# Four attention layers on eight cores: new task costs and one more resource in the planner that sets every engine's order, and mask rows moved to the end of a head's rows

## The chip, the cores and the metric

The kernel runs on eight cores of one Trainium2 chip. Each core computes two of the 16 sequences and exchanges nothing with the others. The metric is the device time of the slowest core in microseconds, as the median of several runs.

## The reference

For a sequence `x` (256 x 128) and a context (1601 x 128) four layers follow each other. All attention has 16 heads of 8 columns.

```
L0: sa = mha(x, x);         x = ln(x + sa)
    ca = mha(x, ctx);       x = ln(x + ca)
    x  = ln(x + relu(x W1 + b1) W2 + b2)
L1: x += causal_attention(ln(x)) ; x += attention(ln(x), ctx)
    x += relu(ln(x) W1 + b1) W2 + b2
L2: scores = scores * m - (1 - m) * 1e10      (m: mask over the context)
    x = ln(x + attention(x, ctx) wo + bo)
L3: q = elu(x); k = elu(ctx); kv = k^T ctx
    x = ln(x + (q kv) / (q . sum(k) + 1e-6))
```

The inputs' biases and scales make some scores large, so the softmax takes the true maximum of each row off, and scores are computed to float32 precision from bfloat16 parts.

## The kernel before, in words

A core has two sequences, called batches 0 and 1, and works on both at once so that one fills the other's waits. A `Job(p, b)` is one attention: p = 0 self and 1 cross of L0, 2 causal self and 3 cross of L1, 4 masked cross of L2; L3 is a few tasks behind it. Below, J41 stands for `Job(4, 1)`.

**One attention.** Queries and keys are split into three bfloat16 parts. For each head a column block of `kx` holds 48 rows of key parts, three rows of ones that meet the query's negative maximum, and three rows of a mask; two heads share a block of 128 partitions, each in one half of 64. Before, rows 0 to 2 of a half are the ones, 3 to 5 the mask (zeros where a job has none), 6 to 53 the keys (`PART_ROWS`, `ALL_ROWS`), and every product contracts over 54 rows. A job has four quads of four heads. For a quad, TensorE computes the scores a first time for the maxima (`mx`, L1085), VectorE reduces them (L1378; L1388 joins the parts), GpSimd splits the maxima into parts (`nm`, L1603 to 1610), TensorE transposes them (`mt`, L1113) and ScalarE writes them into the query's rows (L1218). Then TensorE computes the scores again, transposed (`st`, L1006), ScalarE takes the exponential (L1199), and TensorE multiplies with the values (`pv`, L1024).

**What feeds it.** Queries, keys and values are projected by L1035, L1062 and L1067; a head's parts are put in their rows by a product with a selection matrix, the arrangement (`qr`, L1046, copied out by ScalarE at L1254). A cross job's keys are projected in four chunks (c0 to c3), split by GpSimd (L884 to 891), stored to DRAM (`kstore`, L857) and read back with heads in rows (`kspread`, L1562, and L1567 for the mask rows). For J40 and J41 the split also multiplies by the mask, which is loaded into the tile `phi` (L939).

**One context buffer.** `ctx_n` holds one context at a time, transposed (`load_ctx`, issued by SP at L929, the first one by ScalarE at L1202) or plain for L3 (`load_ctxn`, L946 and L948). The next context may be requested when the last value projection has read the old one. L3's keys are elu of the plain context: GpSimd L1630 (`phik1`), ScalarE's exponential L1308 (`phik2`), VectorE L1482 (`phik3`), then TensorE L1161.

**What sets the order.** The order of all tasks is fixed in Python, before the kernel is built. `make_plan()` (L334) repeatedly picks a task: `stages()` (L155) says which engines a task goes through and for how long by the planner's numbers, `free` says when each engine is free by them, `urgency()` (L265) ranks the tasks that could start, and `takes()` and `gives()` hold single buffers such as `ctx`. Each engine then runs its tasks in the plan's order and waits on semaphores; nothing overtakes. The banks for projections, maxima and transposes are a ring of three, filled in the same order. The planner's numbers are therefore no times, but they decide what stands in front of a wait. `LATER` (L248) shifts batch 1's first job, `BATCH_LEAD` and `SELF_LEAD` favour batch 0 and the self attentions.

**Set-up.** VectorE writes the constant rows (L1323 zeros in six rows, L1325 ones in three), SP's `clear` tasks spread them over `kx` (L949 to 953), and ScalarE requests the first context. J10, the first cross job of batch 0, is `FIRST_CROSS`.

The number of tasks and the arithmetic are the same in the two kernels, but for the rows that a product contracts over.

## Time and profile before

| what | us |
|---|---|
| median of three runs | 781.22 |
| the three runs | 774.96, 781.22, 782.77 |
| the profiled execution | 775.63 |
| its span, slowest core (core 0) | 773.8 |
| spans of the eight cores | 761.9 to 773.8 |

The span goes from the first to the last instruction of the slowest core; the execution has 1.83 us around it. All rows below come from that one execution. TensorE, VectorE, ScalarE and GpSimd (PE, DVE, ACT and POOL in the rows) run beside each other; PEld is TensorE's loading of weights, and SPq, ACTq and POOLq are the rows in which an engine issues a transfer.

### The profile page before, as it was taken

To read this page: it belongs to the slowest core of one execution; us is meant where nothing else is said; L and a number is where in the kernel's file an instruction comes from. 1 tells how busy PE (TensorE), PEld (TensorE's weight loads), DVE (VectorE), ACT (ScalarE), POOL (GpSimd) and SP (SyncE) were. 2 spreads that over 40 slices of the span, in tenths; PEclk is the share of its full clock that TensorE was granted. 3 is DMA by queue.
4 is the path that set the end of the run, shared out by engine and by line. 5 is a ranking of instruction groups with operands and counts; after the bars stand their busy time and mean duration, and the time that the engine had idled before them with its cause. 6 is when DMAs were issued, how large, how long until landed. Compare 5 with 4: busy or idle time off the path is not lost.

```text
span 773.8 us, 15941 instructions; the slowest of 8 cores (761.9 to 773.8 us)
## 1 busy us (share of the span) xinstructions
PE 645.2 (83%) x6316; PEld 293.4 (38%) x6316; DVE 527.1 (68%) x1007; ACT 478.5 (62%) x639; POOL 164.0 (21%) x343
## 2 busy tenths in 40 slices
PE   4697779999989998897999893888995989989882
PEld 3353523333434334453533341333352543333321
DVE  5566368888866785858678672478973478888804
ACT  2377524788758477673777674376874637767670
POOL 2154410633125100101002521450022200000000
PEclk9899955999998999987999997898998878997885
DMA  5124999004743000280001039330084100000000
GB/s 102 41 66 127 140 292 135 2 3 129 95 77 129 1 3 1 42 130 2 1 2 44 1 128 154 67 129 2 1 110 69 44 1 2 1 3 8 2 1 7
DMA packets 12672, 44.33 MB, mean 57 GB/s; under 512 B 1218, under 2 KB 6340, under 8 KB 12470
## 3 DMA queue, kind: packets, MB, share of 16 engines
q0 software_dynamic: 5440, 29.84, 20.1%
q1 hardware_dynamic: 6872, 12.53, 6.8%
q8 instruction: 50, 0.82, 0.5%
q10 hardware_dynamic: 288, 0.95, 0.4%
q14 instruction: 22, 0.18, 0.1%
HBM read 27.67 MB, written 15.04 MB: 55 GB/s over the span
## 4 chain that ended last, share of the span: by engine, by line
PE 59%; DVE 13%; ACT 10%; DMA 10%; issue 5%; POOL 1%; ACTq 0%; SPq 0%; POOLq 0%; DVEq 0%
PE out_bank L1024 20%; PE work L1085 11%; PE score L1006 9%; DVE part_max L1378 8%; PE work L1046 5%; DMA ctx_n<-in_ctxT_dram 5%; ACT probs L1199 4%; DMA kx<-k_parts 3%; ACT qx L1218 2%; PE work L1067 2%; PE work L1062 2%; DMA ctx_n<-in_ctx_dram 2%; ACT qx L1254 2%; PE work L1099 1%; PE work L1161 1%
## 5 line engine op out<-in xcount | busy, mean ns | idle before, releaser
L1378 DVE TENSOR_REDUCE part_max<-work 128x1 f32<-128x512 f32 x576 | 364.3, 683 | 97.7 <-PE work L1085 94.8
L1199 ACT ACTIVATE probs<-score 128x1024 f32<-128x1024 f32 (+1 forms) x344 | 334.5, 1023 | 78.8 <-PE score L1006 69.6
L1085 PE MATMUL work<-kx,qx 54*128 54x512 bf16 (+2 forms) x896 | 191.4, 353 | 41.0 <-DVE part_max L1378 18.6
L1024 PE MATMUL out_bank<-probs,vx 128*9 128x256 f32 (+1 forms) x2752 | 193.4, 396 | 5.0 <-ACT probs L1199 4.3
L1006 PE MATMUL score<-qx,kx 54*128 54x256 bf16 (+1 forms) x1376 | 140.7, 289 | 9.5 <-ACT probs L1199 6.8
L1085 PEld LDWEIGHTS work<-kx,qx 54*128 54x128 bf16 x896 | 52.1, 95 | 176.0 <-issue 87.0
L1024 PEld LDWEIGHTS out_bank<-probs,vx 128*9 128x9 f32 (+1 forms) x2752 | 59.0, 91 | 87.3 <-issue 49.2
L1006 PEld LDWEIGHTS score<-qx,kx 54*128 54x128 bf16 (+1 forms) x1376 | 63.6, 100 | 67.9 <-ACT probs L1199 28.3
L1218 ACT CAST qx<-work 3x512 bf16<-3x512 f32 x80 | 46.0, 575 | 45.3 <-PE work L1113 44.0
L1603 POOL CAST max_part<-neg_max 128x8 bf16<-128x8 f32 x40 | 8.1, 202 | 286.8 <-DVE neg_max L1388 222.5
L1046 PE MATMUL work<-q_part,pick_q 128*128 128x256 bf16 x240 | 42.1, 326 | 13.5 <-DVE q_part L1397 5.6
L1381 DVE TENSOR_REDUCE neg_max<-work 128x2 f32<-128x512 f32 x64 | 41.5, 688 | 16.9 <-PE work L1085 15.1
L1254 ACT ACTIVATE qx<-work,ones_q 128x512 bf16<-128x512 f32 x40 | 27.5, 687 | 37.3 <-PE work L1046 36.5
L1046 PEld LDWEIGHTS work<-q_part,pick_q 128*128 128x128 bf16 x240 | 24.7, 113 | 29.6 <-issue 9.4
L1617 POOL TENSOR_SCALAR var_eps<-mean_var 128x2 f32<-128x2 f32 x16 | 3.6, 223 | 147.9 <-DVE mean_var L1458 147.9
L886 POOL TENSOR_TENSOR k_full<-k_full,k_part 128x400 f32<-128x400 f32 (+1 forms) x24 | 22.8, 952 | 33.0 <-ACT k_part L1279 32.5
L1062 PE MATMUL work<-ctx_n,w_rest 128*128 128x400 f32 (+1 forms) x32 | 17.3, 626 | 14.6 <-DMA ctx_n<-in_ctxT_dram 13.7
L1372 DVE TENSOR_REDUCE part_max<-work 128x4 f32<-128x260 f32 x48 | 18.3, 423 | 10.8 <-PE work L1085 9.5
L1406 DVE TENSOR_SCALAR kx<-work,ones_k 128x512 bf16<-128x512 f32 x16 | 12.0, 749 | 17.4 <-PE work L1046 17.4
L1271 ACT ACTIVATE k_full<-work 128x400 f32<-128x400 f32 (+2 forms) x18 | 8.9, 492 | 22.7 <-PE work L1062 22.2
L1113 PE MATMUL work<-ident_bf,max_part 128*3 128x128 bf16 x320 | 17.4, 235 | 5.5 <-DVE part_max L1378 2.3
L888 POOL TENSOR_TENSOR k_part<-k_full,k_part 128x400 bf16<-128x400 f32 (+1 forms) x24 | 21.4, 894 | 0.8
(144 smaller groups left out, 535.4 us busy)
## 6 DMA issues: line engine op xcount, KB each, us to landing
kx<-k_parts POOLq DMA_DIRECT2D x12, 1200.8 KB, 18.0
k_parts<-k_part POOLq DMA_DIRECT2D x6, 1200.8 KB, 7.5
k_parts<-k_part POOLq DMA_DIRECT2D x6, 800.5 KB, 5.0
ctx_n<-in_ctxT_dram SPq DMA_DIRECT2D x5, 800.5 KB, 9.4
k_parts<-k_part POOLq DMA_DIRECT2D x6, 400.2 KB, 5.6
w_rest<-in_w_rest_dram SPq DMA_DIRECT2D x2, 930.0 KB, 18.5
phi<-in_mask_dram SPq DMA_DIRECT2D x2, 800.5 KB, 15.3
ctx_n<-in_ctx_dram SPq DMA_DIRECT2D x2, 768.0 KB
```

The lines of the kernel that those rows point to most:

```text
L886: ops.tensor_tensor(f, f, part[:, 0, :], ALU.subtract).then_inc(split.sem, 1)
L888: ops.tensor_tensor(part[:, 2, :], f, part[:, 1, :], ALU.subtract).then_inc(split.sem, 1)
L1006: last = nc.tensor.matmul(score[n % 2][0:m, a, x, :], kx[k, j.b][half, pr, 128 * tl:128 * tl + m], qx[j.b][half, pr, :], start=j.p != CAUS ...
L1024: last = nc.tensor.matmul(out_bank[HEAD_SUMS * h4:HEAD_SUMS * h4 + VW, :], vx[k, j.b][0:m, tl, 4 * quad + h4, :], probs[0:m, slot, a, pair ...
L1046: last = nc.tensor.matmul(banks[0][:, SQ * x:SQ * x + SQ], pick[:, 2 * quad + x, c, :, :], src[:, c, :], start=c == 0, stop=c == 2)
L1062: nc.tensor.matmul(banks[0][:, 0:n], wk[j.p], src[:, at:at + n], start=True, stop=True).then_inc(full[0], 1)
L1085: return nc.tensor.matmul(o_, qx[j.b][half, pair, 128 * i:128 * i + 128], kx[k, j.b][half, pair, at:at + n], start=j.p != CAUSAL, stop=sto ...
L1199: nc.scalar.activation(probs[0:m, n % PROB_SLOTS, :, :, :], score[n % 2][0:m], ACT.Exp).then_inc(probs_ready.sem, 1)
L1218: nc.scalar.copy(qx[j.b][HALF * a:HALF * a + 3, 2 * quad:2 * quad + 2, :], bank[HALF * a:HALF * a + 3, :].rearrange("p (h n) -> p h n", h= ...
L1254: nc.scalar.activation(qx[j.b][:, 2 * quad:2 * quad + 2, :].rearrange("p h n -> p (h n)"), bank[:], ACT.Identity, bias=ones_q[:, 0:1]).the ...
L1378: nc.vector.tensor_reduce(part_max[:, slot - 2, h4, i, c:c + 1], s[:], AX_X, ALU.max).then_inc(free, 1)
L1381: nc.vector.tensor_reduce(neg_max[:, slot, :, h4:h4 + 1], s[:].rearrange("q (i n) -> q i n", i=QT), AX_X, ALU.max, negate=True).then_inc(f ...
```

## The change

The head's rows become: ones in 0 to 2, keys in 3 to 50, mask in 51 to 53. Jobs without a mask contract over the first 51 rows only, and the `clear` tasks write three rows of ones instead of six. One memset of VectorE goes.

The planner gets a resource "bus" that all large transfers hold for a time one after the other, and other numbers for the costs of many tasks. `LATER` is 0, the key projections of J10 are ranked first (`KEYS_FIRST`), and the `clear` tasks come in the plan after the request of J10's context. In the changed kernel the lines are six to eight higher: L1068 is the key projection, L1316 the exponential of phi, L1568 the spread of the keys.

```diff
-PART_ROWS = 6
-ALL_ROWS = PART_ROWS + HEAD_ROWS
+MAX_ROWS = 3
+MASK_ROW = MAX_ROWS + HEAD_ROWS
+ALL_ROWS = MASK_ROW + 3
...
     if name == "clear":
-        return [("sp", 2 * DMA_ISSUE), ("dma", 5.0 if cross else DMA_LATENCY)]
+        return [("sp", 2 * DMA_ISSUE), ("bus", 6.0), ("dma", DMA_LATENCY)]
     if name == "load_ctx":
-        return [("act", 2 * DMA_ISSUE), ("dma", 7.0)] if j == FIRST_CROSS else [("sp", DMA_ISSUE), ("dma", 5.0)]
+        return [("act" if j == FIRST_CROSS else "sp", 2 * DMA_ISSUE), ("bus", 5.5), ("dma", DMA_LATENCY)]
...
     if name == "kspread":
-        return [("pool", 1.4), ("dma", 12.0)]
+        return [("pool", 1.4), ("bus", 14.0), ("dma", DMA_LATENCY)]
...
     if name == "mx":
-        return [("pe", 0.7 if j.p == CAUSAL else 0.26), ("dve", 1.28)]
+        return [("pe", 0.8 if j.p == CAUSAL else 0.43), ("dve", 1.3)]
...
-LATER = 1
+LATER = 0
...
+KEYS_FIRST = -4
...
+    if name == "kproj" and j == FIRST_CROSS:
+        return KEYS_FIRST
...
-    free = {e: 0.0 for e in ("pe", "act", "dve", "pool", "sp")}
+    free = {e: 0.0 for e in ("pe", "act", "dve", "pool", "sp", "bus")}
...
-            add("clear", j, after=[("load_x", Job(0, B - 1))])
+            add("clear", j, after=[("load_ctx", FIRST_CROSS)])
...
-                        sp.dma_start(kx[k, j.b][HALF * a:HALF * a + PART_ROWS, :, :],
-                                     const_bf[:, 0:SK].unsqueeze(1).to_broadcast([PART_ROWS, NPAIR, SK])).then_inc(keys_set[j.b], 16)
+                        sp.dma_start(kx[k, j.b][HALF * a:HALF * a + MAX_ROWS, :, :],
+                                     const_bf[:, 0:SK].unsqueeze(1).to_broadcast([MAX_ROWS, NPAIR, SK])).then_inc(keys_set[j.b], 16)
...
+                    rows = ALL_ROWS if masked(j) else MASK_ROW
...
-                            half = slice(HALF * a, HALF * a + ALL_ROWS)
+                            half = slice(HALF * a, HALF * a + rows)
...
-            step(nc.vector.memset(const_rows, 0.0))
-            dve.wait_ge(setup_dve, done[0])
-            step(nc.vector.memset(const_rows[0:3, :], TWO_ONES))
+            step(nc.vector.memset(const_rows, TWO_ONES))
...
-                        nc.gpsimd.dma_start(kx[k, b][HALF * a + PART_ROWS:HALF * a + ALL_ROWS, :, :], by_head(kp_d[k, b], a))\
+                        nc.gpsimd.dma_start(kx[k, b][HALF * a + MAX_ROWS:HALF * a + MASK_ROW, :, :], by_head(kp_d[k, b], a))\
```

SP's own rows stand in the same order in both kernels. Three places of the other engines follow, the kernel before first in each; a row has the line, the operation, what is written from what, the shape and how often it stands there.

TensorE, the last twelve rows up to J41's first key projection (L1062); J31's keys are `kx11`, its queries `qx1`. From the last value projection of J40 to this row there are 17 rows.

```order
L1024 MATMUL out_bank<-probs,vx11 9x256 x8
L1141 MATMUL work2<-ident,ya0 128x128 x2
L1006 MATMUL score0<-qx1,kx11 128x256 x4
L1085 MATMUL work0<-kx11,qx1 128x512
L1085 MATMUL work1<-kx11,qx1 128x512
L1147 MATMUL work2<-yt0,w_rest 128x256 x2
L1006 MATMUL score1<-qx1,kx11 128x256 x4
L1006 MATMUL score0<-qx1,kx11 128x256 x4
L1085 MATMUL work0<-kx11,qx1 128x512
L1085 MATMUL work1<-kx11,qx1 128x512
L1147 MATMUL work2<-yt0,w_rest 128x256 x2
L1062 MATMUL work0<-ctx_n,w_rest 128x400
```

The same place in the changed kernel, where 45 rows stand between the two; the key projection is L1068.

```order
L1052 MATMUL work1<-q_part,pick_q 128x256 x6
L1093 MATMUL work2<-kx11,qx1 128x512
L1093 MATMUL work0<-kx11,qx1 128x512
L1012 MATMUL score1<-qx1,kx11 128x256 x4
L1012 MATMUL score0<-qx1,kx11 128x256 x4
L1093 MATMUL work1<-kx11,qx1 128x512
L1093 MATMUL work2<-kx11,qx1 128x512
L1030 MATMUL out_bank<-probs,vx11 9x256 x8
L1093 MATMUL work0<-kx11,qx1 128x512
L1093 MATMUL work1<-kx11,qx1 128x512
L1012 MATMUL score1<-qx1,kx11 128x256 x4
L1068 MATMUL work2<-ctx_n,w_rest 128x400
```

Before, the first feed-forward layer (L1147) is in front of the key projection. Now the rest of that layer chain, the next query's projection and four arrangements (L1052) are in front of it too, with more of J31's maxima (L1093), scores (L1012) and value products (L1030).

ScalarE, around its exponential of phi for batch 0's L3 (L1308); `x_t1`, `q_full`, `q_part` and `qx1` belong to the next query of batch 1.

```order
L1302 ACTIVATE hid<-work0,w_rest 128x256 x2
L1199 ACTIVATE probs<-score0 128x1024
L1199 ACTIVATE probs<-score1 128x1024
L1302 ACTIVATE hid<-work0,w_rest 128x256 x2
L1199 ACTIVATE probs<-score0 65x1024
L1288 COPY x_t1<-work0 128x256
L1308 ACTIVATE phi<-phi 128x1664
L1243 ACTIVATE q_full<-work1 128x256
L1244 ACTIVATE q_part<-work1 128x256
```

The same place in the changed kernel; the exponential is L1316.

```order
L1296 COPY x_t1<-work0 128x256
L1207 ACTIVATE probs<-score0 65x1024
L1251 ACTIVATE q_full<-work0 128x256
L1252 ACTIVATE q_part<-work0 128x256
L1262 ACTIVATE qx1<-work0,ones_q 128x512
L1226 CAST qx0<-work1 3x512 x2
L1262 ACTIVATE qx1<-work2,ones_q 128x512
L1221 COPY quad_out<-out_bank 128x256
L1207 ACTIVATE probs<-score1 128x1024
L1262 ACTIVATE qx1<-work2,ones_q 128x512
L1316 ACTIVATE phi<-phi 128x1664
```

The copies of the query, three of the four arranged pieces of it, the quad's maxima and its output have moved in front of the exponential.

GpSimd in the first 80 us, at the spread of J10's keys (L1562, `kx10`).

```order
L857 DMA k_parts10<-k_part1 128x1601
L1603 CAST max_part<-neg_max 128x8
L1605 TENSOR_TENSOR max_rest<-neg_max,max_part 128x8
L1608 CAST max_part<-max_rest 128x8
L1610 TENSOR_TENSOR max_part<-max_rest,max_part 128x8
L1617 TENSOR_SCALAR var_eps0<-mean_var0 128x2
L1620 TENSOR_TENSOR rstd0<-var_eps0,half_neg 128x2
L1562 DMA kx10<-k_parts10 48x8x1601 x2
```

The same place in the changed kernel; the spread is L1568.

```order
L862 DMA k_parts10<-k_part1 128x1601
L1609 CAST max_part<-neg_max 128x8
L1611 TENSOR_TENSOR max_rest<-neg_max,max_part 128x8
L1614 CAST max_part<-max_rest 128x8
L1616 TENSOR_TENSOR max_part<-max_rest,max_part 128x8
L1609 CAST max_part<-neg_max 128x8
L1611 TENSOR_TENSOR max_rest<-neg_max,max_part 128x8
L1614 CAST max_part<-max_rest 128x8
L1616 TENSOR_TENSOR max_part<-max_rest,max_part 128x8
L1568 DMA kx10<-k_parts10 48x8x1601 x2
```

The two layer-norm rows (`var_eps0`, `rstd0`) stood in front of the spread and are now behind it, and the spread is row 59 of GpSimd instead of row 69.

## Rows read from the trace of the kernel before

**Rows 1.** The page: its heading and TensorE's busy time.
```profile
span 773.8 us, 15941 instructions; the slowest of 8 cores (761.9 to 773.8 us)
...
PE 645.2 (83%) x6316; PEld 293.4 (38%) x6316; DVE 527.1 (68%) x1007; ACT 478.5 (62%) x639; POOL 164.0 (21%) x343
```

**Rows 2.** Windows of core 0, columns in the first line: stretch, length, engines, clock.
```profile
core 0: us, PE busy (x) PEld busy (x) DVE busy (x) ACT busy (x) POOL busy (x), PEclk, DMA share, GB/s
25.00:96.00 71.00, 56.19 (x504) 31.56 (x504) 39.97 (x79) 43.87 (x71) 30.60 (x65) 0.93 0.44 89
125.00:460.00 335.00, 307.33 (x3120) 136.99 (x3119) 250.43 (x474) 232.99 (x311) 77.94 (x159) 0.94 0.24 49
351.00:372.00 21.00, 15.54 (x104) 8.39 (x94) 14.85 (x36) 6.34 (x14) 2.45 (x7) 0.76 0.01 2
...
475.00:480.00 5.00, 0.00 (x0) 0.00 (x0) 0.00 (x0) 0.00 (x0) 0.00 (x0) 0.50 1.01 206
...
600.00:760.00 160.00, 138.32 (x1440) 60.11 (x1440) 107.71 (x203) 103.67 (x123) 11.14 (x29) 0.84 0.03 7
```

**Rows 3.** The chain that ended last: start, us, step; its context transfers.
```profile
464.91 20.42 DMA ctx_n<-in_ctxT_dram
...
576.84 14.45 DMA ctx_n<-in_ctx_dram
```

**Rows 4.** Timeline, 463 to 502 us: start, length, engine, row, idle before.
```profile
463.57 0.43 PE L1067 MATMUL work<-w_rest,ctx_n 128*65 128x128 f32 x2 [0.18 <-ACTq L1234]
...
464.91 0.33 SPq L929 DMA_DIRECT2D ctx_n<-in_ctxT_dram  x1
...
466.04 0.39 PE L1085 MATMUL work<-kx,qx 54*128 54x512 bf16 x2
...
470.62 1.13 PE L1147 MATMUL work<-yt,w_rest 128*128 128x256 f32 x4 [0.21 <-ACTq L1305]
...
485.46 1.67 PE L1062 MATMUL work<-ctx_n,w_rest 128*128 128x400 f32 x2 [13.71 <-DMA ctx_n<-in_ctxT_dram]
...
492.04 1.03 POOL L884 TENSOR_TENSOR k_full<-k_full,phi 128x400 f32<-128x400 f32 x1 [25.42 <-DMA phi<-in_mask_dram]
...
492.70 1.05 PE L1024 MATMUL out_bank<-probs,vx 128*9 128x256 f32 x16
...
494.01 0.94 PE L1062 MATMUL work<-ctx_n,w_rest 128*128 128x400 f32 x2
...
500.79 0.83 PE L1046 MATMUL work<-q_part,pick_q 128*128 128x256 bf16 x6 [0.63 <-DVE part_max L1378]
```

**Rows 5.** Timeline, 574 to 600 us, columns as in 4.
```profile
574.63 0.43 PE L1067 MATMUL work<-w_rest,ctx_n 128*65 128x128 f32 x2
...
584.72 2.02 PE L1154 MATMUL work<-w_rest,hid 128*128 128x128 f32 x16
...
591.49 4.42 POOL L1630 TENSOR_SCALAR phi<-ctx_n 128x1664 f32<-128x1664 f32 x1 [15.76 <-DVE neg_max L1388]
...
595.95 1.59 ACT L1308 ACTIVATE phi<-phi 128x1664 f32<-128x1664 f32 x1 [6.74 <-POOL phi L1630]
...
598.27 0.61 PE L1085 MATMUL work<-kx,qx 54*128 54x512 bf16 x2 [8.01 <-ACTq L1246]
```

**Rows 6.** Timeline of the start, columns as in 4.
```profile
24.87 0.91 PE L1062 MATMUL work<-ctx_n,w_next 128*128 128x400 f32 x2 [3.48 <-DMA ctx_n<-in_ctxT_dram]
...
72.90 1.38 POOL L1562 DMA_DIRECT2D kx<-k_parts  x2
...
96.17 0.59 PE L1085 MATMUL work<-kx,qx 54*128 54x512 bf16 x3 [2.56 <-DMA kx<-k_parts]
```

**Rows 7.** Groups by form: count, busy us, mean ns, idle before.
```profile
L1006 PE MATMUL score<-qx,kx 54*128 54x256 bf16 x1280 | 130.9, 290 | 9.5 <-ACT probs L1199 6.8 <-ACT qx L1218 2.1
...
L1046 PE MATMUL work<-q_part,pick_q 128*128 128x256 bf16 x240 | 42.1, 326 | 13.5 <-DVE q_part L1397 5.6 <-ACTq L1257 4.0 <-DVE neg_max L1381 2.6
```

**Rows 8.** Transfers, 9 to 13 us: SP's hardware queue, packets, MB, share.
```profile
q1 hardware_dynamic: 60, 0.17, 32.9%
```

**Rows 9.** Cores: span and mean granted clock.
```profile
core 0: 773.8 us, clock 0.888
```

More of the change, by code:

```diff
@@ L161, in stages @@
     if name == "clear":
-        return [("sp", 2 * DMA_ISSUE), ("dma", 5.0 if cross else DMA_LATENCY)]
+        return [("sp", 2 * DMA_ISSUE), ("bus", 6.0), ("dma", DMA_LATENCY)]
     if name == "load_ctx":
-        return [("act", 2 * DMA_ISSUE), ("dma", 7.0)] if j == FIRST_CROSS else [("sp", DMA_ISSUE), ("dma", 5.0)]
+        return [("act" if j == FIRST_CROSS else "sp", 2 * DMA_ISSUE), ("bus", 5.5), ("dma", DMA_LATENCY)]
     if name == "load_rest":
-        return [("sp", 3 * DMA_ISSUE), ("dma", 10.0)]
+        return [("sp", 3 * DMA_ISSUE), ("bus", 14.0), ("dma", DMA_LATENCY)]
     if name == "load_soon":
-        return [("sp", 5 * DMA_ISSUE), ("dma", 4.0)]
+        return [("sp", 5 * DMA_ISSUE), ("bus", 3.0), ("dma", DMA_LATENCY)]
     if name == "load_mask":
@@ L171, in stages @@
     if name == "load_ctxn":
-        return [("sp", 1.3), ("dma", 5.0)]
+        return [("sp", 1.3), ("bus", 5.5), ("dma", DMA_LATENCY)]
     if name == "qproj":
-        return [("pe", 0.5), ("act", 0.6)]
+        return [("pe", 0.6), ("act", 0.9)]
     if name == "kproj":
-        return [("pe", 0.7 if cross else 0.5), ("act", 0.9 if cross else 0.6)]
+        return [("pe", 0.9 if cross else 0.6), ("act", 1.1 if cross else 0.9)]
     if name == "vproj":
-        return [("pe", 0.85), ("dve" if j.p in (0, 1) else "act", 0.6)]
+        return [("pe", 1.1), ("dve" if j.p in (0, 1) else "act", 0.65)]
     if name == "qsplit":
-        return [("dve", 1.8)]
+        return [("dve", 1.35)]
     if name == "ksplit":
-        return [("pool", 1.45 if t[2] in ("part0", "part1") else 0.9)] if cross else [("dve", 0.4)]
+        return [("pool", 1.45 if t[2] in ("part0", "part1") else 0.9)] if cross else [("dve", 0.5)]
     if name == "kstore":
-        return [("pool", 1.0), ("dma", 4.0)]
+        return [("pool", 0.8), ("bus", (6.5, 4.5, 2.5)[t[2]]), ("dma", DMA_LATENCY)]
     if name == "kspread":
-        return [("pool", 1.4), ("dma", 12.0)]
+        return [("pool", 1.4), ("bus", 14.0), ("dma", DMA_LATENCY)]
     if name == "qr":
-        return [("pe", 0.75), ("act", 0.62)]
+        return [("pe", 0.8), ("act", 0.7)]
     if name == "kr":
-        return [("pe", 0.75), ("dve", 0.7)]
+        return [("pe", 0.8), ("dve", 0.76)]
     if name == "mx":
-        return [("pe", 0.7 if j.p == CAUSAL else 0.26), ("dve", 1.28)]
+        return [("pe", 0.8 if j.p == CAUSAL else 0.43), ("dve", 1.3)]
     if name == "mxt":
-        return [("pe", 0.15), ("dve", 0.78)]
+        return [("pe", 0.3), ("dve", 0.78)]
     if name == "nm":
-        return [("dve", 0.25 if cross else 0.02), ("pool", 1.7)]
+        return [("dve", 0.25 if cross else 0.02), ("pool", 1.4)]
     if name == "mt":
@@ L199, in stages @@
     if name == "st":
-        return [("pe", 0.7 if j.p == CAUSAL else 0.28), ("act", 0.99)]
+        return [("pe", 0.7 if j.p == CAUSAL else 0.36), ("act", 0.98)]
     if name == "pv":
-        return [("pe", 0.46 if t[3] == "tail" else 0.92)]
+        return [("pe", 0.6 if t[3] == "tail" else 1.05)]
     if name == "qc":
-        return [("act", 0.35)]
+        return [("act", 0.37)]
     if name in ("tsu0", "tsu1"):
@@ L1081, in _ @@
                                     pe.wait_ge(keys_set[j.b], 2 * 16)
+                    rows = ALL_ROWS if masked(j) else MASK_ROW
                     def max_scores(o_, pair, a, i, at, n, stop=True):
-                        half = slice(HALF * a, HALF * a + ALL_ROWS)
+                        half = slice(HALF * a, HALF * a + rows)
                         return nc.tensor.matmul(o_, qx[j.b][half, pair, 128 * i:128 * i + 128], kx[k, j.b][half, pair, at:at + n],
@@ L1333, in _ @@
                 for r, c in enumerate(order):
-                    at = PART_ROWS + DK * r
+                    at = MAX_ROWS + DK * r
                     step(nc.vector.tensor_copy(pick[:, :, c, :, at:at + DK], by_pair))
-            for ones, at in ((ones_q, 3), (ones_k, 0)):
+            for ones, at in ((ones_q, MASK_ROW), (ones_k, 0)):
                 step(nc.vector.tensor_reduce(ones[:], ident[:].rearrange("q (a n) -> q a n", a=2)[:, :, at:at + 3], XY, ALU.add))
```

6 lines of the change are left out of this document (3 added, 3 removed).

## The prediction, made before the changed kernel was run

> **What bounds the kernel now.** I read the page first: TensorE is busy 645.2 us of the 773.8 of the span, 83%, and no other engine comes near [rows 1]. So the time is TensorE's work plus the stretches in which it stands still, 773.8 - 645.2 = 128.6 us. What to look for next is whether that idle time is spread thin or comes in lumps. The windows say: both. From 125 to 460 us it is thin, 335 - 307.3 = 27.7 us, at a clock of 0.94. From 25 to 96 us it is 14.8 us in 71 [rows 2]. The chain that ended last then shows the lumps, two transfers that nothing covers: 20.42 us of a transposed context and 14.45 us of a plain one [rows 3]. The timeline tells who stands there. TensorE waits 13.71 us at 485.46 for the context of the masked attention of batch 1, before its first key projection L1062, and all engines read 0.00 from 475 to 480 us [rows 2, 4]. ScalarE waits 6.74 us at 595.95 for phi, which GpSimd can begin at 591.49 only, and TensorE 8.01 us behind it [rows 5]. The last wait on a transfer is at the start: 2.56 us at 96.17 for the key rows of the first cross attention [rows 6].
>
> **The masked context, -15 us.** SP requests it at 464.91, 1.3 us after the last value projection of the job before has begun (463.57), and the first key projection starts at 485.46 [rows 4]. Nothing that the change does lands it earlier: it may only be asked when that projection has read the old context, and it still lies beside the spread of batch 0's masked keys. What changes is the work in front of the waiting row. By the order, TensorE had 17 rows between the two, now it has 45, with maxima, scores and value products of batch 1's cross attention of L1 (J31). Their time by single rows: nine pairs of maxima at 0.39, five value products at 1.05, two halves of the first feed-forward layer at 1.13, four head arrangements at 0.83 [rows 4], one second layer at 2.02 [rows 5], nine score blocks of four at 4 x 130.9 / 1280 = 0.41 [rows 7]: 3.5 + 5.25 + 2.26 + 3.32 + 2.02 + 3.7 = 20.1, and some 2 for the short rows left over (an estimate: six, each shorter than an arrangement), so 22 us. The context lands 485.46 - 463.57 = 21.9 us after the same projection. So the wait of 13.71 goes to nearly nothing. With it goes a bit of slow clock: the stretch from 475 to 480 is at 0.50, that is 1.2 GHz, and the projection right behind took 1.67 us against 0.94 for the next one [rows 2, 4]; for this row and its neighbours I count 1.3, which makes 15. Ends: -10, if 4 us of the wait stay because ScalarE or VectorE pace the 45 rows, to -16, if three rows are cured by 0.73 each. What is late next there is the mask: GpSimd's split of the keys waits for it until 492.04 [rows 4], and the maxima split of the quad before, which TensorE needs, now stands ahead of it on GpSimd.
>
> **The plain context, -6 us.** It is asked behind the last value projection (574.63) and travels from 576.84 [rows 3]; phi is ready for ScalarE's exponential at 595.95, and ScalarE had reached it at 595.95 - 6.74 = 589.21 [rows 5]. In the new order ScalarE does the query copies and three of the four query arrangements first, and GpSimd does the next quad's maxima split before phi. TensorE's rows from that projection to the third arrangement are, by the durations just used, 2 x 1.13 + 5 x 0.39 + 4 x 1.05 + 2.02 + 3 x 0.83 + 5 x 0.41 = 15.0, and 2.4 for five short ones (an estimate). 574.63 + 17.4 and a copy of ScalarE give 593, so it waits some 2.8 us in place of 6.74. Of TensorE's 8.01 I let 2 stay, since it has a pair of maxima and scores to do meanwhile. Ends: -2, if the maxima split was the true limit, to -9, if the arrangement at half clock right behind (600 us) is cured too.
>
> **The start, -3 us.** The key projections of the first cross attention move forward (KEYS_FIRST), and its key rows are spread before GpSimd's two layer-norm rows, where they stood behind at 72.90 [rows 6]; ten rows of GpSimd fewer stand ahead of them. The wait of 2.56 goes, and half a microsecond of the first wait below; that makes 3. Against it stands that batch 0's closing chain of the self attention begins ten rows later on TensorE, behind more maxima, scores and three key projections of the next batch. Ends: -10, since 14.8 us of idle time lie in the stretch [rows 2], to +5, since three projections at 0.94 and five blocks at 0.39 [rows 4] come to about that. SP's rows are in the same order as before, so "rows of ones once the context is requested" moves no request; the clear goes out a memset earlier, and it writes three rows instead of six. If half the bytes freed half the transfer engines' time, the context, for which TensorE waits 3.48 us at 24.87 [rows 6], would land up to that much earlier. In the 4 us in which it competes, SP's hardware queue takes 32.9% of the 16 engines' time [rows 8], near 6/16.
>
> The Trainium skill, "DMA: Bandwidth & Descriptors", section "Why a DMA increments its semaphore by 16 and not by 1", says that such a transfer uses as many engines as the largest number up to 16 that divides its slowest dimension, so six rows run on six engines and three rows on three, and each used engine has the same work as before. The trace agrees with its 32.9% [rows 8]. By this rule the context does not land earlier by half the clear, since the three engines still used are as loaded as before; without it the start would be up to 3.5 us shorter and the sum 754.
>
> **The middle, 0.** Measured durations reorder hundreds of rows between 125 and 460 us. The stretch with most to gain or lose is 351 to 372, where a self attention is prepared and ScalarE has 6.34 us of work in 21 [rows 2]. I find no wait there that the new order takes away, and take 0 with ends of -10 (a third of the 27.7 idle us) and +6 (one more lump like this one's 5.5 us of idle TensorE).
>
> **The rows of a matmul, 0.** Unmasked jobs contract over 51 rows instead of 54. A 256-column product with 54 rows takes 290 ns and one with 128 rows 326 [rows 7], so at most 0.5 ns for a row, and 3 rows x 0.5 ns x some 2000 products is 3 us; the slow clock of the second kind explains as much. Ends -3 to 0. VectorE's memset less is hidden by the first weights' load.
>
> **Sum.** 773.8 - 15 - 6 - 3 = 749.8 us of span. The profiled execution took 775.63, 1.83 more than its span, and the median of the runs is 781.22, 5.59 above it: 749.8 + 1.83 + 5.59 = 757.2, so 757 us. By the ends of the terms it is 732 to 780; all of them at one end at once is unlikely, and 745 to 768 is the likeliest case's own range.
>
> **Rivals.**
> 1. The order in the middle gains as well, 10 of the 27.7 us: 747. For it: the costs that the planner uses are now near the trace's rows. Against: that stretch already runs at 92%.
> 2. Only half of the two lumps goes, because transfers land later when the shifted spread, store and request collide: the context has 20.42 us in the chain only because the engines are shared [rows 3]. Then -7.5, -3 and -1 give 769.
> 3. The change does not do what it says: the "bus" is a number in a planner and no resource of the chip, and SP's order is the same. The start then loses 5 and the middle 6, and of the lumps 15 goes: 781 - 15 + 11 = 777.
> 4. Slower, by the clock. The place is the dense part behind 486 us. From 600 to 760 us TensorE is busy 138.3 of 160 us without long stops, at 0.84 [rows 2], while the core's mean is 0.888 [rows 9]. If filling the two lumps leaves no stretch that ends in a restored clock and the whole kernel runs at 0.84, the busy time becomes 645.2 x 0.888 / 0.84 = 682, 37 us more: 794. It decides from the mean at which 24 us are lost: 0.01 costs 645.2 / 0.888 x 0.01 = 7.3 us, so from 0.855. For it: the row just named. Against it: the windows with an idle TensorE are the ones at 0.50, and the densest ones of the middle stand at 0.94 [rows 2].
>
> **Chances.** The forecast 0.54, rival 1 0.10, rival 2 0.14, rival 3 0.11, rival 4 0.11. About 1% is what a measurement of this kernel can tell from no change, here 773 to 789. Forecast and rivals 1 and 2 are faster by more: 0.78; rival 3 is within: 0.11; rival 4 is slower: 0.11. The range is 742 to 778: it leaves out rival 4, the far end of rival 1 and part of rival 3.
>
> **What would show it.** Right, if in the new trace the key projection of the masked job of batch 1 (L1068) waits under 4 us, ScalarE's exponential of phi (L1316) waits 2 to 3 us for GpSimd, the first maxima of the cross attention start near 93 us without a wait for the key rows, and the mean clock is within 0.01 of 0.888. Each lump that is back at its old length refutes its term. The forecast as a whole is wrong if the stretch from 125 us to the masked context is over 6 us longer than before, or if the mean clock is below 0.87.

## The result, and the profile after

The changed kernel takes 730.89 us (median of 4 runs, 729.47 to 732.24) against 780.86 for the kernel before in the same series: a ratio of 0.9377, with a 95% interval of 0.9312 to 0.9442. That is 50 us less; 24 were forecast, and the time lies below the forecast range of 742 to 778. Executions in which four cores show a lower clock and run some per cent longer are left out of every time and ratio below; counted with them, `lumps_off` has the 753.0 and `first_off` the 737.2 us that some expectations quote.

The page of the changed kernel, slowest core (core 1), its heading and TensorE's busy time:

```profile
span 729.7 us, 15941 instructions; the slowest of 8 cores (719.8 to 729.7 us)
...
PE 638.9 (88%) x6316; PEld 291.4 (40%) x6316; DVE 524.5 (72%) x1006; ACT 477.7 (65%) x639; POOL 165.5 (23%) x343
```

TensorE stood still for 128.6 us before [rows 1] and stands for 729.7 - 638.9 = 90.8 now: 38 of the 44 us between the two spans are idle time that went. The rest of the comparison is on core 0, as the rows of before are; this is its heading among the cores:

```profile
core 0: 726.3 us, clock 0.927
```

The timeline around the masked context of batch 1 (start, length, engine, row, idle before and its cause), which answers to [rows 4]:

```profile
467.74 0.27 PE L1073 MATMUL work<-w_rest,ctx_n 128*65 128x128 f32 x1
...
469.17 0.33 SPq L934 DMA_DIRECT2D ctx_n<-in_ctxT_dram  x1
...
489.89 0.94 PE L1068 MATMUL work<-ctx_n,w_rest 128*128 128x400 f32 x2
...
493.30 1.04 POOL L889 TENSOR_TENSOR k_full<-k_full,phi 128x400 f32<-128x400 f32 x1 [13.71 <-DMA phi<-in_mask_dram]
```

The key projection L1068 waits for nothing, where its like waited 13.71 us, and runs at full clock (0.94 us, not 1.67). It starts 22.1 us behind the last value projection, as the sum had it. GpSimd still waits for the mask until 493.30, and nobody waits for GpSimd there.

The plain context, which answers to [rows 5]:

```profile
566.64 4.42 POOL L1636 TENSOR_SCALAR phi<-ctx_n 128x1664 f32<-128x1664 f32 x1 [1.84 <-DMA ctx_n<-in_ctx_dram]
...
571.35 1.59 ACT L1316 ACTIVATE phi<-phi 128x1664 f32<-128x1664 f32 x1
```

GpSimd begins on phi 13.9 us behind the last value projection (552.78 in this trace), not 16.9, and ScalarE comes to its exponential when phi is ready. Its wait of 6.74 us and TensorE's of 8.01 are both gone.

The start, which answers to [rows 6]:

```profile
20.96 0.91 PE L1068 MATMUL work<-ctx_n,w_next 128*128 128x400 f32 x2 [2.89 <-DMA ctx_n<-in_ctxT_dram]
...
60.01 1.31 POOL L1568 DMA_DIRECT2D kx<-k_parts  x2 [0.37 <-issue]
...
97.67 0.39 PE L1093 MATMUL work<-kx,qx 51*128 51x512 bf16 x2
```

The key rows are asked for 12.9 us earlier and no longer waited for, but the first maxima of the cross attention start at 97.67 us, 1.5 later than before. Something else is last there.

Windows of core 0, columns as in [rows 2]:

```profile
125.00:460.00 335.00, 312.27 (x3148) 137.75 (x3148) 255.67 (x483) 235.81 (x316) 78.33 (x159) 0.94 0.22 47
351.00:372.00 21.00, 18.05 (x124) 9.05 (x124) 15.55 (x29) 6.24 (x13) 1.62 (x8) 0.96 0.00 1
580.00:700.00 120.00, 109.48 (x1238) 46.59 (x1241) 96.58 (x181) 88.39 (x103) 11.09 (x29) 0.93 0.03 9
```

The middle is hardly denser: 312.3 us of work in 335 in place of 307.3. The late stretch is the surprise. It has 109.5 us of TensorE's work in 120 (91%) at a clock of 0.93, where 600 to 760 had 86% at 0.84 [rows 2]; 1238 matmuls in 120 us are 10.3 per us, 1440 in 160 were 9.0. VectorE's wait for the maxima, from the lists of waits of this core, fell as well (us in total, times, longest; before and after):

```profile
DVE part_max L1378 <- PE work L1085: 94.8, 128, 6.7
```

```profile
DVE part_max L1384 <- PE work L1093: 71.0, 88, 4.9
```

### The profile page after: what moved, and what is told of

Read it like the earlier page. It is cut to its first block, busy times and chain, and to the rows that moved or that the text cites. A ratio compares the mean times of both kernels' runs of the same rounds, so it can differ in the third digit from the quotient of the medians.

```text
span 729.7 us, 15941 instructions; the slowest of 8 cores (719.8 to 729.7 us)
## 1 busy us (share of the span) xinstructions
PE 638.9 (88%) x6316; PEld 291.4 (40%) x6316; DVE 524.5 (72%) x1006; ACT 477.7 (65%) x639; POOL 165.5 (23%) x343
## 4 chain that ended last, share of the span: by engine, by line
PE 50%; DVE 25%; ACT 13%; issue 7%; DMA 2%; POOL 1%; ACTq 0%; POOLq 0%; DVEq 0%; SPq 0%
DVE part_max L1384 18%; PE out_bank L1030 15%; PE work L1093 10%; ACT probs L1207 6%; PE score L1012 6%; PE work L1052 3%; ACT qx L1226 3%; ACT qx L1262 2%; PE work L1068 2%; PE work L1073 2%; DMA ctx_n<-in_ctxT_dram 2%; PE work L1155 1%; PE score L1006 1%; PE work L1128 1%; PE work L1107 1%
## 5 line engine op out<-in xcount | busy, mean ns | idle before, releaser
L1093 PE MATMUL work<-kx,qx 51*128 51x512 bf16 (+4 forms) x896 | 199.8, 347 | 23.9 <-DVE part_max L1384 9.8
L1030 PE MATMUL out_bank<-probs,vx 128*9 128x256 f32 (+1 forms) x2752 | 191.6, 393 | 8.1 <-ACT probs L1207 4.8
L1012 PE MATMUL score<-qx,kx 51*128 51x256 bf16 (+3 forms) x1376 | 135.2, 283 | 7.6 <-ACT probs L1207 5.8
L1093 PEld LDWEIGHTS work<-kx,qx 51*128 51x128 bf16 (+1 forms) x896 | 55.7, 95 | 163.4 <-issue 71.0
L1030 PEld LDWEIGHTS out_bank<-probs,vx 128*9 128x9 f32 (+1 forms) x2752 | 60.2, 91 | 86.2 <-issue 45.3
L1012 PEld LDWEIGHTS score<-qx,kx 51*128 51x128 bf16 (+3 forms) x1376 | 63.4, 98 | 60.5 <-ACT probs L1207 23.3
L1052 PE MATMUL work<-q_part,pick_q 128*128 128x256 bf16 x240 | 36.7, 296 | 10.7 <-DVE q_part L1403 5.5
L1052 PEld LDWEIGHTS work<-q_part,pick_q 128*128 128x128 bf16 x240 | 22.7, 104 | 24.6 <-ACTq L1265 8.8
L1221 ACT COPY quad_out<-out_bank 128x256 f32<-128x256 f32 x28 | 10.4, 372 | 18.6 <-PE out_bank L1030 17.5
L1435 DVE RECIPROCAL recip<-work 128x16 f32<-128x16 f32 x20 | 5.0, 252 | 23.5 <-PE work L1128 23.4
## 6 DMA issues: line engine op xcount, KB each, us to landing
kx<-k_parts POOLq DMA_DIRECT2D x12, 1200.8 KB, 17.3
k_parts<-k_part POOLq DMA_DIRECT2D x6, 1200.8 KB, 7.1
k_parts<-k_part POOLq DMA_DIRECT2D x6, 800.5 KB, 5.5
ctx_n<-in_ctxT_dram SPq DMA_DIRECT2D x5, 800.5 KB, 7.2
phi<-in_mask_dram SPq DMA_DIRECT2D x2, 800.5 KB, 13.3
```

Of the source, the lines that this page charges most:

```text
L1012: last = nc.tensor.matmul(score[n % 2][0:m, a, x, :], kx[k, j.b][half, pr, 128 * tl:128 * tl + m], qx[j.b][half, pr, :], start=j.p != CAUS ...
L1030: last = nc.tensor.matmul(out_bank[HEAD_SUMS * h4:HEAD_SUMS * h4 + VW, :], vx[k, j.b][0:m, tl, 4 * quad + h4, :], probs[0:m, slot, a, pair ...
L1052: last = nc.tensor.matmul(banks[0][:, SQ * x:SQ * x + SQ], pick[:, 2 * quad + x, c, :, :], src[:, c, :], start=c == 0, stop=c == 2)
L1093: return nc.tensor.matmul(o_, qx[j.b][half, pair, 128 * i:128 * i + 128], kx[k, j.b][half, pair, at:at + n], start=j.p != CAUSAL, stop=sto ...
```

## The experiments

All kernels were timed against the kernel before on the same chip. To read where a run gains, its span is cut where SP requests J41's context, a row that all of them have at one place of SP's order. Means over the eight cores of one profiled execution, in us; "row" is TensorE's row of J40's last value projection, just ahead of that request:

| run | time | ratio, 95% interval | row | to the request | from there |
|---|---|---|---|---|---|
| before | 780.86 | 1 | 923 | 461.1 | 305.9 |
| changed | 730.89 | 0.9377 (0.9312 to 0.9442) | 942 | 466.6 | 257.4 |
| layout | 779.39 | 0.9991 (0.9962 to 1.0019) | 923 | 463.4 | 307.5 |
| plan | 733.84 | 0.9409 (0.9357 to 0.9461) | 942 | 470.3 | 258.6 |
| lumps_off | 752.8 | 0.965 (0.9588 to 0.9712) | 923 | 463.8 | 279.2 |
| lumps_dur | 752.1 | 0.9648 (0.96 to 0.9696) | 945 | 490.3 | 254.6 |
| lumps_rates | 755.8 | 0.97 (0.9653 to 0.9747) | 938 | 484.9 | 264.2 |
| bus_only | 765.43 | 0.984 (0.977 to 0.991) | 930 | 466.1 | 288.0 |
| lumps_back | 752.61 | 0.9662 (0.9614 to 0.9709) | 942 | 469.7 | 277.2 |
| bus_off | 732.44 | 0.9407 (0.9354 to 0.9461) | 919 | 459.3 | 267.5 |
| first_off | 735.99 | 0.9448 (0.941 to 0.9487) | 943 | 471.8 | 257.9 |
| later_on | 750.88 | 0.9635 (0.9595 to 0.9675) | 942 | 487.5 | 257.8 |
| costs_old | 766.08 | 0.9835 (0.98 to 0.987) | 935 | 478.3 | 281.5 |
| dur_later | 738.62 | 0.9498 (0.9426 to 0.957) | 945 | 476.9 | 254.9 |
| off_later | 755.23 | 0.9708 (0.9651 to 0.9766) | 923 | 467.6 | 279.1 |
| later_minus | 746.7 | 0.9599 (0.9544 to 0.9655) | 942 | 484.0 | 257.9 |
| stop | 739.97 | 0.9503 (0.9437 to 0.9568) | 942 | | |
| ctx_first | 762.82 | 0.9765 (0.9729 to 0.9801) | 923 | 462.1 | 294.2 |

A kernel whose request stands 20 rows further back has done some 10 us more by then (an estimate: 45 rows were 22 us), so that much is to be moved from "to the request" to "from there" before two rows of the table are compared. `stop` has the request itself moved.

**Rows or order: `layout` and `plan`.** The change in two halves. `layout` is the kernel before with the new rows (all that hangs on the first diff); `plan` has the costs, the bus, LATER, KEYS_FIRST and the clear's new place (all that hangs on the second), and the old rows.

```diff
-PART_ROWS = 6
-ALL_ROWS = PART_ROWS + HEAD_ROWS
+MAX_ROWS = 3
+MASK_ROW = MAX_ROWS + HEAD_ROWS
+ALL_ROWS = MASK_ROW + 3
```

```diff
-    free = {e: 0.0 for e in ("pe", "act", "dve", "pool", "sp")}
+    free = {e: 0.0 for e in ("pe", "act", "dve", "pool", "sp", "bus")}
```

> The kernel before with the new rows alone (ones, keys, mask; 51 rows in unmasked jobs; the clear writes three rows, one memset less), the planner as before, so that the order on every engine is that of before. Theory 'order' (all of the gain is the new order of the rows): 778 to 783 us, no change. Rival 'rows' (what the forecast lacks, some 20 to 25 us, comes from the shorter products and the smaller clear): 755 to 765 us.

> The new planner alone, with the old rows (54 rows in all products, six rows cleared, two memsets). Theory 'order': 729 to 734 us, as the whole change. Rival 'rows': 750 to 757 us.

The rows do nothing that can be measured; the order has nearly all. The changed kernel is another 3 us faster than `plan`, and the intervals of the two ratios overlap, so no credit is given for that.

**The two stops alone: `lumps_off`.**

```diff
+    if name == "load_ctx" and j == Job(MASKED, 1):
+        return [("sp", DMA_ISSUE), ("dma", 20.0)]
...
     if name == "load_ctxn":
-        return [("sp", 1.3), ("dma", 5.0)]
+        return [("sp", 1.3), ("dma", 14.0)]
```

> The kernel before with two numbers of its planner changed (20.0 in place of 5.0 for the context of J41, 14.0 in place of 5.0 for the plain context): its order is that of before up to TensorE's row 923, and 51 rows instead of 18 stand between the request of J41's context and its first key projection; the rest of the planner is old. Theory 'stops' (a stop of TensorE also costs clock and pace behind it, so that the late part of the kernel gets faster as soon as the two stops are gone): the two stops and some 15 us of the rest go, 736 to 745 us. Rival 'rates' (the late part is faster because the measured costs mix the rows better there, whatever the stops do): only the two stops go, 752 to 760 us.

752.8 us, in the range of 'rates'. Two numbers give 26.7 us from the request on (305.9 to 279.2), near the 21 forecast for the stops, and nothing ahead of it. So the rest of the gain has another source.

**A stop put back: `stop`.**

```diff
                     wait_apart(sp, v_ready.sem, v_ready.at((prev, len(VCHUNK[CROSS]) - 1)))
+                    if j == Job(MASKED, 1):
+                        ahead = [a for a in PLAN[:PLAN.index(("kproj", j, 0))] if a[0] == "st"]
+                        wait_apart(sp, scores_ready.sem, scores_ready.at(ahead[-1][1:]))
```

> The changed kernel with the same order on every engine, but SP holds the request of J41's context until the scores that stand last before J41's first key projection are made; so TensorE must stop at that projection for about a transfer, 8 to 14 us, W in the trace. Theory 'stops': the time grows by W and 4 us or more on top, as the clock behind is lower than in the changed kernel. Rival 'rates': it grows by W within 2 us, 740 to 745 us, and the stretches behind are as fast as without the stop.

TensorE, core 0, at the held request (columns as above):

```profile
489.31 0.38 PE L1015 MATMUL score<-qx,kx 51*128 51x256 bf16 x4
495.72 1.67 PE L1071 MATMUL work<-ctx_n,w_rest 128*128 128x400 f32 x2 [6.03 <-DMA ctx_n<-in_ctxT_dram]
...
499.26 1.54 PE L1033 MATMUL out_bank<-probs,vx 128*9 128x256 f32 x16
500.73 0.39 PE L1096 MATMUL work<-kx,qx 51*128 51x512 bf16 x2
```

The stop W was 6.0 us here and 4.7 to 6.0 on the cores (5.2 in the mean), less than the 8 to 14 expected, since the context, asked over 20 us later, lands in 5.8 us. The time rose by 739.97 - 730.89 = 9.1 us, of which some 2 are there ahead of the stop (J31's context is asked at 216.7 us, in the changed kernel at 214.6; means over the cores). So W costs W and some 2 to 4 us on top, and rows just behind it are slow: the projection takes 1.67 us and the value product 1.54, where 0.94 and 1.05 are usual, and at 500.73 the rows are at their usual 0.39 again. The later part was slowed by 1 us at most: the plain context is asked 9.5 us later than in the changed kernel, and the end comes 10.6 later. Both theories had half of it.

**The costs of the engines: `lumps_dur` and `lumps_rates`.** `lumps_off` with the new costs of all engine tasks, or of a quad's steps only (mx, mxt, nm, mt, st, pv, qc).

```diff
-        return [("pe", 0.7 if j.p == CAUSAL else 0.26), ("dve", 1.28)]
+        return [("pe", 0.8 if j.p == CAUSAL else 0.43), ("dve", 1.3)]
```

> The kernel before with the two numbers of the run before (753.0 us), and all of the change's new costs of TensorE's, ScalarE's, VectorE's and GpSimd's tasks; no bus, no ranking of the first key projections. Theory 'rates' (with the two stops gone, what is left to the changed kernel's 731 us comes from the measured costs, which mix maxima, scores and value products better in the late part): 731 to 740 us, and the late part as fast as in the changed kernel. Rival 'bus' (the bus, its transfer numbers or KEYS_FIRST are what is missing): 748 to 756 us.

> As the run with all new costs, but only those of the four steps of a quad are new (maxima, their transpose and split, scores, value products, the output's copy); the costs of projections, splits and arrangements are old. Theory 'rates': these are the numbers that count, so 731 to 742 us. Rival 'projections' (the costs of projections and arrangements decide): 748 to 756 us.

By the total, the theory missed both times: 752.1 and 755.8 are no better than 752.8 and lie in the rivals' ranges. By the halves it was right behind the request and blind ahead of it. From the request on, all new costs give 254.6 us, as fast as the changed kernel, and the quad's numbers give 264.2. With 22 rows (some 11 us) less to do there than `lumps_off`, the new costs are worth 279.2 - 254.6 - 11 = 14 us (18 if the last 2465 matmuls of either are compared: 272.4 and 254.5). VectorE's wait for the maxima over the whole span falls; `lumps_off` and then `lumps_dur`, core 0:

```profile
DVE part_max L1380 <- PE work L1087: 91.9, 123, 4.6
```

```profile
DVE part_max L1380 <- PE work L1087: 68.3, 91, 4.2
```

Only half of that lies behind the request (39.8 to 27.3 us); the other half lies ahead of it, where these costs lose. The clock says more. Windows near the end, in the same order:

```profile
595.00:715.00 120.00, 105.58 (x1158) 42.21 (x1162) 92.55 (x173) 83.09 (x98) 11.21 (x29) 0.87 0.03 9
```

```profile
600.00:720.00 120.00, 106.36 (x1264) 44.45 (x1264) 92.23 (x173) 91.19 (x107) 12.51 (x29) 0.94 0.04 9
```

TensorE is busy for 88% and 89%, but at 0.94 in place of 0.87 it does 106 more matmuls in the same time. Over the last 2465 matmuls of this core it is busy for 230.6 and 219.1 us and idle for 41.8 and 35.7. So most of the gain is faster rows and not shorter waits. Whether the new order raises the clock by its shorter waits, or the clock shortens the waits, no run separates.

But ahead of the request the new costs lose: 490.3 against 463.8, some 16 us after the rows are allowed for. So in the changed kernel something else must give that back.

**What gives it back: `bus_off`, `first_off`, `later_on`, `costs_old`.** The changed kernel with one part undone each: the transfers' old costs without the bus (and the two numbers of `lumps_off`); no KEYS_FIRST; LATER at 1; the old engine costs (and 20.0 for J41's context). One line of each:

```diff
-        return [("pool", 1.4), ("bus", 14.0), ("dma", DMA_LATENCY)]
+        return [("pool", 1.4), ("dma", 12.0)]
...
-    if name == "kproj" and j == FIRST_CROSS:
-        return KEYS_FIRST
...
-LATER = 0
+LATER = 1
...
-        return [("pe", 0.8 if j.p == CAUSAL else 0.43), ("dve", 1.3)]
+        return [("pe", 0.7 if j.p == CAUSAL else 0.26), ("dve", 1.28)]
```

> The changed kernel without the bus: the transfers have the old costs, but for the two numbers that keep the stops away (20.0 for J41's context, 14.0 for the plain ones); LATER, KEYS_FIRST and the engines' costs are new. The run with all new engine costs and neither bus nor KEYS_FIRST lost some 20 us ahead of 390 us and was as fast as the changed kernel behind. Theory 'bus' (the bus is what keeps the early part from that loss): 748 to 756 us. Rival 'first keys' (LATER and KEYS_FIRST do): 729 to 736 us.

> The changed kernel without KEYS_FIRST, so the first key projections of J10 are ranked as before; all else is new. Theory 'bus': 729 to 737 us. Rival 'first keys': the early part loses 10 to 20 us, 741 to 751 us.

> The changed kernel with LATER at 1 as before, KEYS_FIRST and all else new. Theory 'bus': 729 to 737 us. Rival 'first keys' in the form that LATER is the part that counts: 741 to 751 us.

> The changed kernel with the old costs of the engines' tasks and 20.0 for J41's context, so that the stop there stays away; bus, LATER and KEYS_FIRST are new. Theory 'rates for the late part' (behind the two stops the new costs are worth some 15 us): 743 to 751 us, the loss behind 480 us. Rival: the costs are worth nothing once bus and KEYS_FIRST are there: 729 to 736 us.

`bus_off` lies in its rival's range, `first_off` below its rival's, `later_on` in it. The bus is worth nothing beyond the two numbers (732.44). KEYS_FIRST is worth 5 us and LATER 20, all of it ahead of the request. Without the new costs 35 us are lost, more than the 12 to 20 expected: some 20 behind the request, once its 7 rows less are allowed for, but also 15 ahead of it. LATER at 0 seems good with the new costs and bad with the old.

**LATER and the costs, without the rest: `dur_later`, `off_later`, `later_minus`.** `lumps_dur` and `lumps_off` with LATER at 0, and the changed kernel with LATER at -1.

```diff
-LATER = 1
+LATER = 0
...
-LATER = 0
+LATER = -1
```

> The kernel before with three parts of the change alone: the two numbers that keep the stops away, the new engine costs, and LATER at 0. Neither the bus nor KEYS_FIRST nor the new rows. Theory 'LATER with the costs' (the costs make the late part fast and LATER takes away what they lose ahead of 390 us): 735 to 741 us, as the changed kernel without KEYS_FIRST (737.2). Rival (bus and KEYS_FIRST are needed to keep the early part): 746 to 754 us.

> The kernel before with the two numbers and LATER at 0, its old engine costs kept. Theory 'LATER with the costs' (LATER is worth something with the new costs only): 750 to 768 us, no better than the 753.0 us with LATER at 1. Rival 'LATER alone': 731 to 740 us.

> The changed kernel with LATER at -1, which ranks batch 1's first job higher still. Theory 'phase' (what counts is that batch 1's scores are not used up when its causal attention is prepared near 340 us, for which 0 is enough): within 10 us of 731 us on either side, and a stretch of 340 to 370 us in which ScalarE has at least 10 us of work if it is fast, less than 7 if it is slow. Rival 'more is better': 715 to 725 us.

LATER takes 13.5 us off the new costs (752.1 to 738.6) and nothing off the old (752.8 to 755.2). Two numbers, the costs and LATER bring the time to 738.6, the whole change to 730.9. `later_minus`, at 746.7, refutes "more is better" and also lies outside the 10 us allowed. Windows of core 0 from 340 us on, where batch 1's causal attention is prepared, for the changed kernel, `lumps_dur`, `later_on` and `later_minus` in turn:

```profile
340.00:370.00 30.00, 26.29 (x242) 12.28 (x239) 25.13 (x53) 15.72 (x23) 3.50 (x12) 1.00 0.04 14
```

```profile
340.00:370.00 30.00, 22.09 (x88) 11.51 (x88) 20.41 (x48) 5.42 (x13) 2.66 (x8) 0.60 0.11 28
```

```profile
340.00:370.00 30.00, 24.34 (x113) 10.82 (x113) 23.31 (x49) 5.49 (x12) 3.07 (x11) 0.66 0.00 1
```

```profile
340.00:370.00 30.00, 23.99 (x110) 10.84 (x111) 23.14 (x49) 4.81 (x10) 3.46 (x12) 0.66 0.00 1
```

The three that lost have 5 us of ScalarE's work there and a clock of 0.60 to 0.66; the changed kernel has 15.7 and 1.00, and falls to 0.53 from 370 to 380 us. In `later_on` ScalarE stands idle up to the transposed input of that attention:

```profile
349.69 0.37 ACT L1296 COPY x_t<-work 128x256 f32<-128x256 f32 x1 [17.18 <-PE work L1149]
```

It would be easy to say that LATER at 0 takes this wait away. But `dur_later`, 13.5 us faster than `lumps_dur`, has it too:

```profile
353.13 0.37 ACT L1290 COPY x_t<-work 128x256 f32<-128x256 f32 x1 [17.21 <-PE work L1143]
```

Its clock from 340 to 370 us is 0.63, and `first_off`, with LATER at 0, also waits 17.21 us there, at 0.75. So the wait is not what LATER at 0 removes. With the costs alone LATER's gain is made much earlier: `lumps_dur` asks for J31's context at 242.0 us and `dur_later` at 228.5 (means over the cores, each after 1700 matmuls on core 0), and from there to J41's request they take 248.3 and 248.4. In the changed kernel, against `later_on`, 8 of the 21 us are made by J31's request (214.6 and 222.6) and 13 behind it, where this wait may have its part. What LATER does at the start was not traced.

**Two transfers' old numbers, and the transfers' new ones alone: `lumps_back`, `bus_only`.** The changed kernel with the old numbers for J41's context and the plain one; and with bus and transfer numbers, but the old engine costs, LATER at 1 and no KEYS_FIRST. The edit of the first; that of the second is the last three of the four above.

```diff
+    if name == "load_ctx" and j == Job(MASKED, 1):
+        return [("sp", DMA_ISSUE), ("dma", 5.0)]
...
+    if name == "load_ctxn" and j.b == 0:
+        return [("sp", 1.3), ("dma", 5.0)]
```

> The changed kernel with the old numbers for two transfers only, the context of J41 and the plain context of batch 0 (5.0 each, off the bus): the order is the changed one up to that request, then 23 rows instead of 46 stand ahead of the key projection, and five rows fewer ahead of ScalarE's exponential of phi. Theory 'rates': a stop of about 10 us is back at J41 and costs half as much again, as the held request did (9.1 us for a stop of 5 to 6), the late part stays fast: 743 to 751 us. Rival 'stops' (a stop also slows what is behind it to the end): 755 to 770 us.

> The changed kernel with the bus and the new transfer numbers, but the old costs of the engines' tasks, LATER at 1 and no KEYS_FIRST. 26 rows instead of 46 then stand between the last value projection and J41's first key projection, about 13 us of work against 22 us of transfer. Theory 'rates': a stop of some 9 us is back, the late part is as slow as before: 757 to 768 us. Rival 'bus': 731 to 742 us.

`lumps_back` has its stop back (11.10 us at J41's projection; ScalarE's wait for phi is back as well, at 5.1) and is 22 us slower, twice the stop with the plain context's part included, just above the range given. `bus_only` is in its range for a wrong reason: there is no stop at J41, though only 25 rows stand in front. Its SP and GpSimd rows, core 0:

```profile
464.58 0.33 SPq L932 DMA_DIRECT2D ctx_n<-in_ctxT_dram  x1
...
465.67 1.30 POOL L1566 DMA_DIRECT2D kx<-k_parts  x2 [3.75 <-DMA k_parts<-k_part]
```

and its transfers from 462 to 500 us (KB each, us to landing), against 20.42 us for the context before [rows 3]:

```profile
kx<-k_parts POOLq DMA_DIRECT2D x2, 1200.8 KB, 19.4
...
ctx_n<-in_ctxT_dram SPq DMA_DIRECT2D x1, 800.5 KB, 4.6
```

Here the context is asked 1.1 us ahead of the spread of J40's keys and lands in 4.6 us.

**Only that: `ctx_first`.**

```diff
+                    if j == Job(MASKED, 0):
+                        wait_apart(pool, ctx_loaded.sem, ctx_loaded.at(Job(MASKED, 1)))
                     for a in range(2):
                         nc.gpsimd.dma_start(kx[k, b][HALF * a + PART_ROWS:HALF * a + ALL_ROWS, :, :], by_head(kp_d[k, b], a))\
```

> The kernel before with its order on every engine and one wait more: GpSimd issues the spread of J40's keys (two transfers of 1200.8 KB) only after J41's context has landed, where it was issued 0.85 us ahead of that request. In the run with bus and old costs the request came 1.1 us ahead of the spread and landed in 4.6 us, against 20.4 before. Theory 'behind the spread' (the stop of 13.7 us is the price of being asked behind the spread on shared transfer engines): the context lands in 4 to 7 us, the stop at J41's first key projection goes, and the time falls by the stop and what hangs on it, to 758 to 766 us. Rival 'late anyway' (the spread's own reader or the mask is late next, or the context takes as long as before): 772 to 781 us.

762.82 us, in the range of 'behind the spread', with one wait added and every engine's order unchanged. Core 0:

```profile
460.76 0.33 SPq L929 DMA_DIRECT2D ctx_n<-in_ctxT_dram  x1
...
466.35 1.37 POOL L1564 DMA_DIRECT2D kx<-k_parts  x2 [6.39 <-DMA ctx_n<-in_ctxT_dram]
467.23 0.41 PEld L1062 LDWEIGHTS work<-ctx_n,w_rest 128*128 128x128 f32 x2
467.44 0.83 PE L1062 MATMUL work<-ctx_n,w_rest 128*128 128x400 f32 x2
```

The context has landed within 5.6 us and the stop of 13.7 us (11.8 to 13.7 on the cores) is gone, for 18 us of time. From J41's request to that of the plain context the run takes 97.8 us, in the mean of the cores, where the kernel before takes 111.5: 13.7 less; where the rest of the 18 is gained was not located. So the stop was the price of asking the context 0.85 us behind two transfers of 1200.8 KB. The change did not shorten the transfer (19.6 us in the changed kernel, asked 4.2 us behind them); it put work in front of its reader.

## Why the prediction was wrong

**The masked context, -15, and the plain context, -6: right in place and mechanism.** Both waits are gone, and the rows in front filled the time as added up. Together they measure 26.7 us (`lumps_off`) where the sum had 21. Two things can be seen that make the difference: the plain one left no wait at all, because the context lands 3 us earlier than I took over from before, and rows at half clock behind each stop are cured, which `stop` shows for the first. I had counted 1.3 us of these and none at the second. "Nothing that the change does lands it earlier" stands for the masked one, but I missed that the order of two requests, and not the request's time alone, made the transfer long.

**The failed step: the sum ended at the two lumps.** Apart from them I left the stretch behind the masked context as it was, with "measured durations reorder hundreds of rows" for the middle alone. The new costs give 14 us behind the request (`lumps_dur` against `lumps_off`). VectorE waits some 12 us less for maxima there, and TensorE's rows run at 0.94 in place of 0.87. The row that I quoted for a rival, 86% busy at 0.84 from 600 to 760, was the sign that something could be gained there; I read it only as a danger.

**The middle, 0: right as a sum, wrong as a story.** The cut to the request, with the 19 rows (9 us) further that the changed kernel has come, gains 461.1 - 466.6 + 9 = 4 us, which is also all of the start and middle together, where I had 3. But it is no stretch that the change leaves alone: ahead of the request the costs lose some 16, LATER gives 13 back and KEYS_FIRST 5, and with the costs alone LATER's part is made ahead of 228 us, so at the start rather than in the middle.

**The start, -3: right about the wait, wrong about the end.** The key rows came 12.9 us earlier, yet the first maxima are 1.5 us later than before. In front of them the last product of the moved closing chain (L1138, L1130 before) starts at 96.40 us where it started at 92.67, and the clock from 25 to 96 us is 0.87 and not 0.93. That is the loss I had as the upper end.

**The rows of a matmul, 0:** `layout` gives 0.9991.

**The step from span to median.** I added 5.59 us, by which the median stood above the profiled execution. This offset is no part of either kernel: the profiled execution of before was near the fastest of its runs (775.63, with 774.96 to 782.77), and the changed kernel's took 731.59 us, 0.7 above its median of 730.89. So the spans show 44 of the 50 us, and carrying the offset over makes some 6 of the 26 us by which the sum missed. By its terms the sum's low end is also 733 and not 732, and rival 2 comes to 769.7; nothing hangs on either.

Together: 26.7 and 14 behind the request, 4 ahead of it and 6 of offset make 51, against the 50 measured.

**The rivals.** Clock (rival 4) did not happen: the mean rose from 0.888 to 0.927. The test "within 0.01 of 0.888" failed on the good side. Rival 1 had more gain from the order, which came, but behind the masked context and not in the middle. Rival 2 is refuted, as both waits are gone, though its remark that the context is long because the engines are shared is borne out by `ctx_first`. Rival 3's remark that the bus is no resource of the chip was true (`bus_off`), and harmless.

**The page cited.** SP's queue took 16.1% of the transfer engines' time from 9 to 13 us in the changed kernel, near 3/16, after 32.9%:

```profile
q1 hardware_dynamic: 32, 0.09, 16.1%
```

This agrees with the Trainium skill, "DMA: Bandwidth & Descriptors", section "Why a DMA increments its semaphore by 16 and not by 1", on the number of engines. For the context's landing the runs do not agree with each other: 15.0 us before, 13.7 in `plan` (six rows), 13.2 in `layout` and 11.2 in the changed kernel (three rows). What half the clear gives its neighbour stays open.

## What to carry to other kernels

Look at what a long transfer was issued behind before you pile work in front of its reader: one wait on the larger transfer gave 18 us here, without a new order. When a scheduler's numbers change, split the span at a milestone that all versions share, as two halves moved by 15 us in opposite directions and the total showed nothing. And price a stop of TensorE of five microseconds or more above its own length: `ctx_first` gave 14 to 18 us for a stop of 12.8, `stop` cost 7 to 9 for 5.2 (stops in the mean of the cores).

## What the runs showed of the hardware that was not expected

A context of 800.5 KB lands in 4.6 us when it is asked 1.1 us ahead of the spread, and in 19.6 to 20.4 when asked 0.85 to 4.2 us behind it. From 465 to 485 us of the kernel before, the two queues moved (packets, MB, share):

```profile
q0 software_dynamic: 351, 2.15, 69.3%
q1 hardware_dynamic: 186, 1.09, 30.3%
```

The packets are of one size (6 KB), and GpSimd's queue, with the spread and the mask rows in flight, got two for one of SP's, with the context and a mask. The Trainium skill, "DMA: Bandwidth & Descriptors", section "Queues, rings and completion order", says that an engine goes round the queues that have work, a packet at a time. If its packets were those counted here, two queues would get one for one; the measured two to one decides. Why it is so was not tried.

The mean granted clock counts idle time too. I priced 0.01 of it at 7.3 us; it rose by 0.039 on core 0, which would be 28 us, while TensorE's busy time on that core fell by 10.5 (645.2 to 634.7). The means stand for 173 us at half clock before (2 x (1 - 0.888) x 773.8) and 106 now; in the traces TensorE was idle in 47 of them before and in 20 now. So 27 of the 67 us are idle time at 0.50 that is gone and was counted already, and in the other 40 TensorE was busy at half clock; its busy time fell by only the 10.5.
